# Order of the transposes on TensorE, of a bias and a norm in the drain, and of the last stores, in a one-core delta-rule transformer block

## The chip, the cores and the metric

The kernel runs on one core of one Trainium2 chip. The metric is the device time of one execution in microseconds (us), lower is better. Kernels are timed in several executions, and the median is given.

## What is computed

The input is `x` of shape 16 x 512 x 128 (16 sequences, 512 tokens, width 128), float32. One block of attention with a delta rule, a gated feed-forward part, a layer norm, and then a linear layer whose input is rounded to fp8:

```python
# attention, H = 16 heads of dk = 8
a = rmsnorm(x, ln1)
q, k = l2norm(silu(a @ Wq)), l2norm(silu(a @ Wk))      # per head
v, beta = silu(a @ Wv), sigmoid(a @ Wb)
# delta rule, over tokens: S += beta * k (v - S k)^T ; o = S q
h = x + o @ Wo
y = rmsnorm(h, ln2)
h = h + silu(y @ Wg) * (y @ Wu) @ Wd                   # Wg, Wu: 128 x 512
w = layernorm(x + h)
# linear layer
w_q = fp8_e4m3(clip(w / input_scale, -448, 448)) * input_scale
out = layernorm(w + w_q @ (W8 * weight_scale).T + bias)
```

## The kernel before

The 512 tokens of each sequence are cut into 16 segments of T = 32 tokens; a segment of all 16 sequences is 512 rows of width 128, held as 128 partitions x 4 x 128. All intermediate work is float32. One loop over the segments, written out, runs on all engines (`every_iteration`, `body(s, ...)`), each engine with its own list of steps; semaphores join them. It is a software pipeline: in iteration s VectorE (DVE) runs the scan of segment s, while other engines project segment s + 2, sum the read-out of s - 1, run the feed-forward part of s - 2, quantise for s - 3 and s - 4, and store s - 5. After the loop comes a drain, `last_segments(a, b, c, d)` with a, b, c, d = 12, 13, 14, 15.

The parts that matter here:

- **DVE** scans a segment in 56 slots (8 chunks of 7 operations); other work is put between slots: the steps of a reciprocal square root for all norms of the iteration in slots 1 to 14, two `gated` products `act <- gate * up` (L1462) at slots 36 and 39, `exponents` (`magic`, L1403) at slot 45. The next slot waits behind whatever stands before it.
- **GpSimd (POOL)** runs in each iteration the second half of the read-out product of the segment before (`read_out`, `qs_prod`, L304), `quantise`, `prepare` (waits for the norms), two `gated` products of its own (L1248), `clip` (L1231), `solve` (L356, L359), and the first half of the read-out product of s, which waits for the scan and for `exponents`.
- **TensorE (PE)** in iteration s: projections of s + 2; `sum_read_out(s-1, 0)` (L525, waits for `qs_prod`); one more projection and head sums; `add_residual_z(s-2)`; `sum_read_out(s-1, 1)`; `transpose_xq(s-4)` (L502) into `ps_g[0]`; `add_residual_h(s-1)` (L665: xr times the identity, the first product into the bank `ps_h`, to which `attention_out(s-1)` adds later); `transpose_y(s-2)` (L502) into `ps_g[1]`; four times `gate_up` (L541, L542), of which the first waits for `yT`; then `attention_out`, `transpose_xn`, `add_w_and_bias`, `linear`, `down`. The order in the queue is written out by hand.
- **ScalarE (ACT)** in iteration s, around the change: `scale_y(s-2)` (four ACTIVATE, L847, signals `y_ok`), `copy_xqT(s-4)` (L893), `copy_yT(s-2)` (L898, signals `yT_ok`), `copy_sums(s-1, 1)`, `scale_w(s-3)`, `silu_gate(s-2, 0)` and `(.., 1)`, `scale_xs(s-3)`, `scale_yout(s-5)`, `silu_gate(s-2, 2)` (L868), for which the DVE's `gated` at slot 36 waits.
- **Drain, GpSimd**: `gated(c, 0)`, `gated(c, 1)`, then `clip(b)` (needs xs of b), `quantise(b)` (needs `magic` of b), `add_bias_apart(b)` (L1269: `w1b <- w1 + bias`, needs w1 of b and r of a), and the same three for c. **Drain, PE**: after `down_alone(c)` comes `add_w1b_apart(b, ps_h)` (L665, needs that w1b, the squares of h of d, and r), then `transpose_y(d)`, `add_residual_z(d)` (needs z of c, the DVE's `add_z`), and `last_gate_up(d, 0)` (L639). **Drain, DVE**: `gated(c, 3)`, `exponents(b)`, `moments("r12")` (four BN_STATS and four BN_AGGR), `whole_norm("h15")` (ten small operations; waits for ACT's squares of h of d and gives ACT the factor for y of d), `add_z(c)` (L1430), `moments("z14")`, `last_norm("z14")`.
- **Stores**: the output of a segment goes out as R = 4 DMAs of 64 KB (`store_rows`, L290). SyncE (SP) issues those of segments 0 to 14; for the last one, both queues wait for `last_yout_ok` = 2 and take two DMAs each.

Of the kernel before, what the change touches and what calls it, by code (L numbers as in the profile page):

```python
# [53 lines left out]
def build(nc, x, Wq, Wk, Wv, Wb, Wo, ln1, ln2, Wg, Wu, Wd, W8, bias, iscale, wscale, out):  # L54
# [8 lines left out]
    NSEG = S // T  # L63
# [7 lines left out]
    R = P // T  # L71
# [18 lines left out]
    with ctx:  # L90
# [62 lines left out]
        xh, y = sb("xh", [P, J, D]), sb("y", [P, J, D])  # L153
# [88 lines left out]
        last_stored = sem("last_stored")  # L242
# [6 lines left out]
        def done(v):  # L249

            return max(0, min(v, NSEG))
# [34 lines left out]
        def store_rows(eng, n, src, rows, signal):  # L286

            for r in rows:
                dst = out.rearrange("(j r) t d -> r t j d", r=R)[r]
                eng.dma_start(dst[bass.ds(n * T, T), :, :], src[r * T:(r + 1) * T, :, :]).then_inc(signal, 16)  # L290
# [79 lines left out]
        def _(sp):  # L370
# [116 lines left out]
            for n in range(NSEG - 5, NSEG - 1):  # L487
                store(n)
            sp.wait_ge(last_yout_ok, 2)
            store_rows(sp, NSEG - 1, xh, range(R // 2), last_stored)  # L490
            sp.wait_ge(y_stored[0], NSEG // 2 * (16 * R))
            sp.wait_ge(y_stored[1], (NSEG // 2 - 1) * (16 * R))
            sp.wait_ge(last_stored, 16 * R)
# [3 lines left out]
        def _(pe):  # L497
# [217 lines left out]
            def add_residual_h(n, r_done):  # L715

                pe.wait_ge(xr_in[n % 2], (n // 2 + 1) * (16 * R))
                wait(pe, r_ok, r_done)
                wait(pe, h_ok, n)
                add(ps_h, xr[n % 2], True)  # L720
# [15 lines left out]
            def transpose_y(n):  # L736
                pe.wait_ge(y_ok, n + 1)
                wait(pe, act_ok, n * VC)
                transposes(ps_g[1], y, ident, ytr_ok)
# [9 lines left out]
            def body(s, par, pair_of, has):  # L749
                if has(2):  # L750
                    for i in range(3):
                        project(s + 2, i)
                if has(-1):
                    sum_read_out(s - 1, 0)
                if has(2):
                    project(s + 2, 3)
                    sum_heads(s + 2)
                if has(-2):
                    add_residual_z(s - 2)
                if has(-1):  # L760
                    sum_read_out(s - 1, 1)
                if has(-4):
                    wait(pe, qkv_ok, done(s + 3) * 5 - 3)
                    transpose_xq(s - 4, done(s - 2))
                if has(-1):
                    add_residual_h(s - 1, done(s - 4))
                if has(-2):
                    wait(pe, qkv_ok, done(s + 3) * 5 - 2)
                    transpose_y(s - 2)
                if has(-2):  # L770
                    for c in range(FC):
                        gate_up(s - 2, c, done(s - 3))
                if has(-1):
                    attention_out(s - 1)
                if has(3):
                    transpose_xn(s + 3, done(s - 1))
                if has(-4):
                    add_w_and_bias(s - 4, done(s))
                    linear(s - 4)
                if has(-2) and s < LAST:  # L780
                    down(s - 2)
# [55 lines left out]
        def _(sc):  # L837
# [162 lines left out]
            def last_yout_half(n):  # L1000

                sc.wait_ge(z_ok, n)
                sc.wait_ge(last_ok, last_end["r15"])
                i = last_at["r15"]
                for j in range(J // 2):
                    last = activation(xh[:, j, :], last_banks[0][:, j * P:(j + 1) * P], ACT.Identity, scale=last_rs[:, i, j:j + 1],
                                      bias=last_shift[:, i, j:j + 1])
                last.then_inc(last_yout_ok, 1)
                sc.wait_ge(last_yout_ok, 2)
                store_rows(sc, n, xh, range(R // 2, R), last_stored)  # L1010

            def last_squares(n, normed):

# [197 lines left out]
        def _(pool):  # L1211
# [16 lines left out]
            def clip(n):  # L1228

                pool.wait_ge(xs_ok, n + 1)  # L1230
                nc.gpsimd.tensor_scalar(xs[:], xs[:], FP8_MAX, -FP8_MAX, ALU.min, ALU.max).then_inc(quant_ok, 1)  # L1231
# [12 lines left out]
            def gated(n, c):  # L1244
                pool.wait_ge(silu_ok, n * FC + c + 1)
                pool.wait_ge(up_ok, n * PC + c + 1)
                wait(pool, wd_ok, n)
                tt(act[:, c, :], pool_gate[c][:], pool_up[c][:], ALU.mult).then_inc(pool_act_ok, 1)  # L1248
# [17 lines left out]
            def add_bias_apart(n):  # L1266
                pool.wait_ge(w1_ok, n + 1)
                wait(pool, r_ok, n - 1)
                tt(w1b[n % 2][:], w1[n % 2][:], bias_b[:].unsqueeze(1).broadcast_to([P, J, D]), ALU.add).then_inc(w1b_ok, 1)  # L1269
# [27 lines left out]
            def last_segments(a, b, c, d):  # L1297

                pool.wait_ge(scan_ok, d * SEG_OPS + 6 * SCAN_OPS)
                read_out_product(tt, d % 2, 1, 0, HALF // 2).then_inc(qs_ok, 1)  # L1300
                quantise(a)
                add_bias(a)
                add_residuals(c)
                gated(c, 0)
                gated(c, 1)
                clip(b)
                quantise(b)
                add_bias_apart(b)
                clip(c)
                quantise(c)  # L1310
                add_bias_apart(c)

            pool.wait_ge(u_ok, 1)
            scaled(tt, qn_rows[0], 0, rs_qk[:, 0]).then_inc(rows_ok, 1)
# [5 lines left out]
        def _(dve):  # L1320
# [215 lines left out]
            def whole_norm(name, ready, free):  # L1536
                for i in range(len(norm_steps(name))):
                    norm(name, i, ready, free)

            def last_segments(a, b, c, d):  # L1540

                dve.wait_ge(scan_ok, NSEG * SEG_OPS)
                read_out_product(V.tensor_tensor, d % 2, 1, HALF // 2, HALF // 2).then_inc(last_qs_ok, 1)
                moments("z13", z[b % 2], z_ok, b + 1)
                last_norm("z13")
                add_r(a)
                moments("r11", r[(a - 1) % 2], r_ok, a)
                gated(c, 2)
                gated(c, 3)
                exponents(b)  # L1550
                moments("r12", r[a % 2], r_ok, a + 1)
                whole_norm("h15", ((ssh_ok, d + 1),), ((y_ok, d),))
                add_z(c)
                moments("z14", z[c % 2], z_ok, c + 1)
                last_norm("z14")
                last_gated(d, 0)
                last_gated(d, 1)
                last_norm("r11", "r12")
                exponents(c)
                last_gated(d, 2)  # L1560
                last_gated(d, 3)
                moments("z15", tok_z, wd_ok, d + 1)
                last_norm("z15")
                moments("r13", tok_h, lin_ok, b + 1)
                last_quantise(d, 0)
                last_quantise(d, 1)
                moments("r14", tok_p, lin_ok, c + 1)
                last_norm("r13", "r14")
                last_moments()
                last_norm("r15")  # L1570
                last_yout(d)
# [88 lines left out]
```

## Time and profile before

| | us |
|---|---|
| median of 3 runs | 600.09 |
| lowest and highest of them | 595.47, 600.88 |
| the profiled execution, its own time | 600.45 |
| its span, first to last instruction | 598.7 |

Outside the span lie 1.75 us. Mean granted TensorE clock 0.936 of full speed. Busy shares of the span: DVE 89%, PE 82%, POOL 77%, ACT 69%. In iterations 6 to 13 an iteration takes 31.6 to 31.9 us; the drain begins at about 540 us. In a timeline row the columns are the start in us, the duration in us (for several merged instructions from the first start to the last end), the engine, the line, the operation, the output tile and its inputs, the shapes and the count; in brackets stands the idle time of the engine just before, and what ended it. The ends of matmuls are modelled, so from one PE row to the next the difference of the starts is the better measure.

### The profile page before, as it was taken

Reading aid. Unit: us, or ns where it says so; the run is one execution under the profiler, and the core shown is the slowest. Engines: PE = TensorE matmul, PEld = TensorE weight load, DVE = VectorE, ACT = ScalarE, POOL = GpSimd, SP = SyncE. Lnnn points to the kernel's source line nnn. Section 1 sums busy time; section 2 is a strip of 40 time slices with the busy share of each in tenths; the row PEclk is TensorE's granted clock in tenths of the full one; section 3 lists DMA queues with packets and bytes.
Section 4 is the critical chain, followed back from the end, with each engine's and each line's share of the span. In section 5 each row is a group of like instructions: output and inputs, shape, how many; then the busy total and the mean of one; then the engine's idle time right before and its main releaser. Section 6 shows DMA issues by size and latency. Waiting matters only on the chain.

```text
span 598.7 us, 9044 instructions
## 1 busy us (share of the span) xinstructions
PE 488.6 (82%) x2153; PEld 307.8 (51%) x2153; DVE 531.2 (89%) x1421; ACT 411.9 (69%) x1282; POOL 458.6 (77%) x334
## 2 busy tenths in 40 slices
PE   3654457979799989898989899898989788789881
PEld 1211334555555655564646465656555565648551
DVE  2589999999998999999999999999999999977666
ACT  4662343758669788888887878889696838274474
POOL 1008787896989998999899998999899989756430
PEclk9766677989999999999999999999999989799997
DMA  5856063543608071726364645536170803030112
GB/s 136 167 116 139 0 95 95 81 110 58 132 18 166 24 139 52 129 79 100 107 95 115 94 113 83 125 61 131 35 146 27 156 17 72 1 71 19 18 35 54
DMA packets 205716, 51.07 MB, mean 85 GB/s; under 512 B 163168, under 2 KB 205408, under 8 KB 205664
## 3 DMA queue, kind: packets, MB, share of 16 engines
q1 hardware_dynamic: 205088, 50.24, 41.3%
q8 instruction: 18, 0.29, 0.2%
q14 instruction: 34, 0.28, 0.2%
q10 hardware_dynamic: 576, 0.26, 0.2%
HBM read 27.93 MB, written 22.54 MB: 84 GB/s over the span
## 4 chain that ended last, share of the span: by engine, by line
DVE 41%; PE 31%; POOL 12%; issue 8%; ACT 6%; DMA 0%; ACTq 0%; DVEq 0%; POOLq 0%
PE ps_p L525 12%; DVE states L1502 11%; DVE outer_bank L1493 7%; DVE ws_prod L1486 7%; POOL qs_prod L304 6%; DVE scan_bank L1491 6%; PE ps_z L665 3%; POOL solve_tmp L356 2%; POOL wu_rows L359 2%; DVE act L1462 2%; PE ps_g L541 2%; PE ps_x L661 2%; PE ps_h L665 2%; PE ps_p L542 2%; PE ps_g L542 2%
## 5 line engine op out<-in xcount | busy, mean ns | idle before, releaser
L1502 DVE TENSOR_TENSOR states<-states,outer_bank 128x128 f32<-128x128 f32 x512 | 145.4, 284 | 11.6
L525 PE MATMUL ps_p<-qs_prod,ident 128*128 128x256 f32 x496 | 126.7, 413 | 34.2 <-POOL qs_prod L304 33.0
L304 POOL TENSOR_TENSOR qs_prod<-states,qn_rows 128x2048 f32<-128x2048 f32 (+1 forms) x32 | 142.9, 4486 | 3.6 <-DVE magic L1403 2.2
L525 PEld LDWEIGHTS ps_p<-qs_prod,ident 128*128 128x128 f32 x496 | 101.9, 209 | 68.2 <-POOL qs_prod L304 44.4
L1491 DVE TENSOR_REDUCE scan_bank<-ws_prod 128x64 f32<-128x576 f32 x128 | 97.2, 760 | 3.3
L1486 DVE TENSOR_TENSOR ws_prod<-scan_bank,states 128x512 f32<-128x512 f32 x128 | 88.4, 690 | 5.0
L1493 DVE TENSOR_TENSOR outer_bank<-scan_bank,kb_rows 128x512 f32<-128x512 f32 x128 | 89.1, 696 | 2.8
L359 POOL TENSOR_TENSOR wu_rows<-wu_rows,solve_tmp 128x768 f32<-128x768 f32 (+2 forms) x45 | 58.0, 1290 | 3.5
L1248 POOL TENSOR_TENSOR act<-pool_gate,pool_up 128x512 f32<-128x512 f32 x30 | 38.1, 1276 | 23.3 <-ACT pool_up L865 19.6
L696 PE MATMUL ps_z<-wd,act 128*128 128x128 f32 x448 | 53.1, 277 | 1.0 <-DVE act L1462 1.0
L356 POOL TENSOR_TENSOR solve_tmp<-pair,wu_rows 128x768 f32<-128x768 f32 (+2 forms) x45 | 48.3, 1072 | 5.5 <-DVE pair L1511 3.1
L696 PEld LDWEIGHTS ps_z<-wd,act 128*128 128x128 f32 x448 | 51.2, 192 | 1.6 <-DVE act L1462 1.5
L324 POOL TENSOR_TENSOR qn_rows<-raw,rs 128x512 f32<-128x512 f32 x16 | 23.2, 1449 | 34.4 <-DVE ws_prod L1630 34.4
L324 POOL TENSOR_TENSOR wu_rows<-raw,rs 128x512 f32<-128x512 f32 x15 | 21.8, 1450 | 27.4 <-DVE rs L1368 15.0
L1042 ACT ACTIVATE betaT<-ps_x 16x512 f32<-16x512 f32 x16 | 9.4, 586 | 47.0 <-PE ps_x L661 47.0
L502 PE MATMUL ps_x<-ident,xn 128*128 128x128 f32 x64 | 12.4, 326 | 34.4 <-ACT xn L847 20.3
L541 PE MATMUL ps_g<-yT,wg 128*128 128x512 f32 x60 | 32.2, 618 | 9.6 <-ACT yT L898 9.6
L1162 ACT ACTIVATE ws_prod<-wu_rows 128x512 f32<-128x512 f32 x15 | 17.2, 1146 | 22.3 <-POOL wu_rows L359 22.2
L343 POOL TENSOR_TENSOR pair_prod<-wu_rows,kb_rows 128x384 f32<-128x384 f32 (+2 forms) x45 | 31.3, 723 | 1.2
L856 ACT ACTIVATE o_lane<-ps_p 128x256 f32<-128x256 f32 x32 | 19.4, 607 | 16.5 <-PE ps_p L525 14.5
L541 PE MATMUL ps_x<-yT,wg 128*128 128x512 f32 x60 | 30.6, 592 | 0.0
L542 PE MATMUL ps_g<-yT,wu 128*128 128x512 f32 x60 | 30.6, 592 | 0.0
(221 smaller groups left out, 1141.6 us busy)
## 6 DMA issues: line engine op xcount, KB each, us to landing
d_qkv<-qkvT SPq DMA_DIRECT2D x48, 256.0 KB, 4.4
raw<-d_qkv SPq DMA_DIRECT2D x32, 384.0 KB, 3.8
xr<-in_L_attn_hidden_states SPq DMA_DIRECT2D x64, 64.0 KB, 2.0
d_o<-o_lane SPq DMA_DIRECT2D x16, 256.0 KB, 2.2
oT<-d_o SPq DMA_DIRECT2D x16, 256.0 KB, 3.1
xa<-in_L_attn_hidden_states SPq DMA_DIRECT2D x62, 64.0 KB, 2.3
out<-yout SPq DMA_DIRECT2D x60, 64.0 KB, 2.0
d_stat<-ssT SPq DMA_DIRECT2D x32, 32.0 KB, 2.1
```

The source lines that it names most:

```text
L304: return tensor_tensor(qs_prod[half][:, :, cols].rearrange("p k (t s v) -> p t s v k", s=SL, v=DK), states[:, t0:t0 + count].rearrange("p ...
L324: return tt(dst[:, :, :, 0:DK], raw[:, which].rearrange("p s d t -> p t s d"), per_token(r), ALU.mult)
L356: tt(tmp, coef.unsqueeze(4).broadcast_to(shape), wc[:, :, j:j + 1].broadcast_to(shape), ALU.mult).then_inc(solve_ok, 1)
L359: tt(wc[:, :, j + 1:C], wc[:, :, j + 1:C], tmp, ALU.subtract).then_inc(solve_ok, 1)
L525: last = mm(ps_o, ident[:], qs_prod[half][:, k, :], start=(k == 0), stop=(k == DK - 1))
L541: mm(to_gate[:], wg[:, c * P:(c + 1) * P], yT[:], start=True, stop=True)
L542: mm(to_up[:], wu[:, c * P:(c + 1) * P], yT[:], start=True, stop=True).then_inc(gu_ok, 1)
L696: last = mm(ps_z[:, j * P:(j + 1) * P], act[:, c, j * P:(j + 1) * P], wd[:, c, :], start=False, stop=(j == J - 1 and c == FC - 1))
L1486: V.tensor_tensor(ws_prod[par][:, t0:t0 + C, :, :, 0:DK], w_chunks[:, c % 2 * C:c % 2 * C + C].unsqueeze(3).broadcast_to([P, C, SL, DK, DK ...
L1491: V.tensor_reduce(nu, ws_prod[par][:, t0:t0 + C], AX_X, ALU.add).then_inc(scan_ok, 1)
L1493: V.tensor_tensor(outer.rearrange("p c (s v k) -> p c s v k", s=SL, v=DK), nu.unsqueeze(4).broadcast_to([P, C, SL, DK, DK]), kb_rows[par][ ...
L1502: V.tensor_tensor(states[:, t0 + i, :], states[:, (t0 + i - 1) % T, :], outer[:, i, :], ALU.subtract).then_inc(scan_ok, 1)
```

## The change

Four edits. On PE, `transpose_y(s-2)` and its waits stand ahead of `add_residual_h(s-1)` in every iteration in which both run (s = 2 to 15). On GpSimd, in the drain, `add_bias_apart` stands ahead of `clip` and `quantise`, for b and for c. On DVE, in the drain, the norm of h of the last segment stands ahead of the moments of r of segment 12. Of the twelve DMAs with which the last three segments leave (13, 14 and 15), SP issued ten and ACT two; now SP issues nine and ACT three.

```diff
--- before.py
+++ after.py
@@ -487,7 +487,7 @@
             for n in range(NSEG - 5, NSEG - 1):
                 store(n)
             sp.wait_ge(last_yout_ok, 2)
-            store_rows(sp, NSEG - 1, xh, range(R // 2), last_stored)
+            store_rows(sp, NSEG - 1, xh, range(1), last_stored)
             sp.wait_ge(y_stored[0], NSEG // 2 * (16 * R))
             sp.wait_ge(y_stored[1], (NSEG // 2 - 1) * (16 * R))
             sp.wait_ge(last_stored, 16 * R)
@@ -762,11 +762,11 @@
                 if has(-4):
                     wait(pe, qkv_ok, done(s + 3) * 5 - 3)
                     transpose_xq(s - 4, done(s - 2))
-                if has(-1):
-                    add_residual_h(s - 1, done(s - 4))
                 if has(-2):
                     wait(pe, qkv_ok, done(s + 3) * 5 - 2)
                     transpose_y(s - 2)
+                if has(-1):
+                    add_residual_h(s - 1, done(s - 4))
                 if has(-2):
                     for c in range(FC):
                         gate_up(s - 2, c, done(s - 3))
@@ -1007,7 +1007,7 @@
                                       bias=last_shift[:, i, j:j + 1])
                 last.then_inc(last_yout_ok, 1)
                 sc.wait_ge(last_yout_ok, 2)
-                store_rows(sc, n, xh, range(R // 2, R), last_stored)
+                store_rows(sc, n, xh, range(1, R), last_stored)
 
             def last_squares(n, normed):
 
@@ -1303,12 +1303,12 @@
                 add_residuals(c)
                 gated(c, 0)
                 gated(c, 1)
+                add_bias_apart(b)
                 clip(b)
                 quantise(b)
-                add_bias_apart(b)
+                add_bias_apart(c)
                 clip(c)
                 quantise(c)
-                add_bias_apart(c)
 
             pool.wait_ge(u_ok, 1)
             scaled(tt, qn_rows[0], 0, rs_qk[:, 0]).then_inc(rows_ok, 1)
@@ -1548,8 +1548,8 @@
                 gated(c, 2)
                 gated(c, 3)
                 exponents(b)
+                whole_norm("h15", ((ssh_ok, d + 1),), ((y_ok, d),))
                 moments("r12", r[a % 2], r_ok, a + 1)
-                whole_norm("h15", ((ssh_ok, d + 1),), ((y_ok, d),))
                 add_z(c)
                 moments("z14", z[c % 2], z_ok, c + 1)
                 last_norm("z14")
```

## Rows read from the trace of the kernel before

**Rows 1.** Timeline, PE and ACT, iteration 9, around the change (columns as told above)

```profile
330.63 1.26 ACT L847 ACTIVATE y<-h,rs 128x128 f32<-128x128 f32 x4
331.64 1.08 PE L665 MATMUL ps_h<-xr,ident 128*128 128x512 f32 x2
...
332.56 0.60 PE L502 MATMUL ps_g<-ident,y 128*128 128x128 f32 x4
333.84 1.12 PE L541 MATMUL ps_g<-yT,wg 128*128 128x512 f32 x2 [0.69 <-ACT yT L898]
```

**Rows 2.** Timeline, DVE idle before the first gated product, iterations 3, 4, 15

```profile
149.44 0.69 DVE L1462 TENSOR_TENSOR act<-gate,ps_g 128x512 f32<-128x512 f32 x1 [0.63 <-ACT gate L868]
182.40 0.69 DVE L1462 TENSOR_TENSOR act<-gate,ps_g 128x512 f32<-128x512 f32 x1 [1.00 <-ACT gate L868]
...
534.29 0.69 DVE L1462 TENSOR_TENSOR act<-gate,ps_g 128x512 f32<-128x512 f32 x1 [2.81 <-ACT gate L868]
```

**Rows 3.** Waits from 190 to 507 us: us in total, times, longest

```profile
DVE act L1462 <- ACT gate L868: 2.1, 6, 0.8
```

**Rows 4.** Windows, iteration 9: length, busy PE, PEld, DVE, ACT, POOL, PE clock, DMA

```profile
316.89:348.51 31.62, 28.84 (x135) 18.24 (x135) 30.01 (x74) 26.74 (x89) 29.47 (x22) 1.00 0.53 110
```

**Rows 5.** Timeline, ACT and PE, iterations 3 and 15

```profile
139.95 1.26 ACT L847 ACTIVATE y<-h,rs 128x128 f32<-128x128 f32 x4
140.74 1.02 PE L665 MATMUL ps_h<-xr,ident 128*128 128x512 f32 x2
...
524.20 0.60 ACT L893 ACTIVATE xqT<-ps_g 128x512 bf16<-128x512 bf16 x1 [2.84 <-PE ps_g L502]
```

**Rows 6.** Timeline, POOL, iteration 2 and the end of iteration 9

```profile
114.32 1.27 POOL L1248 TENSOR_TENSOR act<-pool_gate,pool_up 128x512 f32<-128x512 f32 x1 [1.40 <-ACT pool_up L865]
...
348.51 9.08 POOL L304 TENSOR_TENSOR qs_prod<-states,qn_rows 128x2048 f32<-128x2048 f32 x2 [0.36 <-DVE magic L1403]
```

**Rows 7.** Timeline, all engines, the drain from 555 to 570 us

```profile
555.16 1.27 POOL L1248 TENSOR_TENSOR act<-pool_gate,pool_up 128x512 f32<-128x512 f32 x1 [1.22 <-ACT pool_gate L864]
...
559.76 0.86 DVE L1418 BATCH_NORM_STATS2 last_stats<-r 128x6 f32<-128x128 f32 x4
559.93 0.61 POOL L1236 TENSOR_SCALAR magic<-magic 128x512 f32<-128x512 f32 x1 [2.41 <-DVE magic L1403]
...
560.48 0.23 ACT L847 ACTIVATION_READ_ACCUMULATOR hh<-ps_h 128x1 f32 x1
...
560.95 0.15 DVE L1381 TENSOR_SCALAR scan_bank<-sumsq 128x4 f32<-128x4 f32 x1
...
562.94 1.28 ACT L847 ACTIVATE y<-h,rs 128x128 f32<-128x128 f32 x4 [2.23 <-DVE rs L1368]
...
563.44 0.69 DVE L1430 TENSOR_TENSOR z<-ps_z,xh 128x512 f32<-128x512 f32 x1 [0.53 <-PE ps_z L589]
...
564.50 1.13 PE L665 MATMUL ps_h<-w1b,ident 128*128 128x512 f32 x2 [1.10 <-POOL w1b L1269]
...
567.62 1.02 PE L639 MATMUL ps_g<-yT,wg 128*128 128x512 f32 x2
...
569.60 0.69 DVE L1411 TENSOR_TENSOR act<-pool_gate,ps_g 128x512 f32<-128x512 f32 x1 [1.95 <-PE ps_g L640]
```

**Rows 8.** Timeline of the DMA issues at the end

```profile
592.19 3.72 SPq L290 DMA_DIRECT2D out<-yout  x8
...
594.91 0.90 ACTq L290 DMA_DIRECT2D out<-xh  x2
595.96 0.93 SPq L290 DMA_DIRECT2D out<-xh  x2
```

**Rows 9.** Windows, one microsecond of the end (columns as in rows 4)

```profile
596.00:597.00 1.00, 0.00 (x0) 0.00 (x0) 0.00 (x0) 0.00 (x0) 0.00 (x0) 0.50 0.90 204
```

**Rows 10.** Timeline, PE, start of the read-out sum in iterations 4 and 5

```profile
161.81 5.41 PE L525 MATMUL ps_p<-qs_prod,ident 128*128 128x256 f32 x16 [3.29 <-POOL qs_prod L304]
...
194.78 3.72 PE L525 MATMUL ps_p<-qs_prod,ident 128*128 128x256 f32 x16 [1.31 <-POOL qs_prod L304]
```

## The prediction

> **What bounds the kernel now.** I read the chain that ended last first, over a middle iteration and over the drain. In the middle it goes in a ring through the engines: the DVE's slot 45 lets GpSimd begin the read-out product, PE sums it, does its adds and transposes, waits for ScalarE's copy yT, runs the gate and up products, ScalarE makes the third silu, and the DVE's gated product at slot 36 closes the ring. Then I read, in the timeline and the waits, what the DVE stands still for. From iteration 3 to 15 that is only ever this gated product: 0.63 and 1.00 in iterations 3 and 4, 2.81 in iteration 15 [rows 2], and between them 2.1 us in six waits, the longest 0.83 in iteration 5 [rows 3]; the other five (7, 9, 11, 13, 14) share the rest, some 0.26 each. In 6, 8, 10 and 12 it never waits. By windows it is busy 30.0 of 31.6 us in a middle iteration [rows 4], and the remaining 1.6 are the gaps between small dependent operations. So the ring over PE and the DVE's own work are nearly equally long, and a shorter ring is worth what the DVE waits for it, no more.
>
> **Part 1, transpose_y ahead of the add.** The same instructions run. Let T be the start of the add. Now the transposes start at T + 0.92 (331.64 to 332.56) and the gate product 1.28 later (332.56 to 333.84), PE being idle for 0.69 of it [rows 1]. With the order changed the add fills that idle time, but it is longer than it. By starts the add takes 0.92 where its row says 1.08, so modelled ends are 0.16 late, and the transposes take 0.60 - 0.16 = 0.44. The gate product then comes 0.44 + 0.92 = 1.36 after the transposes begin, and not 1.28. Were y there at T, the relief would be 0.92 + 1.28 - 1.36 = 0.84. But ACT ends y at 330.63 + 1.26 = 331.89, 0.25 after T [rows 1]; with 0.04 for the signal the relief is 0.55. This is a new wait. Behind it stand the add, the gate products and attention_out, which all wait for y in either order, save the add. The edit turns into a loss only where y comes more than 0.84 after T, and then of no more than 1.36 - 1.28 = 0.08 an iteration. In iterations 2 and 3 y ends 0.47 after T (141.21 against 140.74 [rows 5]), so the relief is 0.33. In iteration 15 ACT, which makes y just ahead of xqT, was idle for 2.84 before xqT [rows 5]: y is early, the relief 0.84. Iterations 13 and 14 look like it.
>
> What the DVE gets of this:
> - Iteration 2: the DVE doesn't wait, but GpSimd does, 1.40 us for pool_up [rows 6]. Its chain through solve to the read-out product comes 0.33 sooner, and the ring of iteration 3 with it.
> - Iteration 3: 0.33 + 0.33 against a wait of 0.63: all of it, 0.63.
> - Iterations 4 and 5: waits of 1.00 and 0.83, relief 0.55 each: 1.10.
> - The five short waits: all, 1.30 in sum. Half of the relief is lost there, as the DVE has become the bound. In 6, 8, 10 and 12 all of it is lost.
> - Iteration 15: 2.81 against 0.84: 0.84.
>
> Sum 3.87. Bounds: GpSimd's read-out product now waits only 0.36 for the DVE [rows 6], so with the DVE 0.26 faster GpSimd is itself close to late; if that takes back the 1.30, 2.6 remain. If in some executions the ring is longer (a low clock), the most is the full relief of all fourteen: 2 x 0.33 + 9 x 0.55 + 3 x 0.84 = 8.1.
>
> **Part 2, bias first on GpSimd.** PE's product with w1b waits 1.10 us for GpSimd's L1269, which stands behind quantise(b), and that behind the DVE's magic, for which GpSimd idles 2.41 us [rows 7]. After the change the bias starts when gated(c, 1) ends, at 555.16 + 1.27 = 556.43, its w1 being ready by then. It is the same kind of operation, so it takes 1.27 and ends at 557.7. Behind it clip(b) starts later, by less than 1.27, inside the idle 2.41: hidden. PE's product starts when down_alone(c) is through, 564.50 - 1.10 = 563.40; its other condition, ACT's squares, is met at 560.48 + 0.23 = 560.71. Late next is y of segment 15: ready at 562.94 + 1.28 + 0.04 = 564.26, where PE arrives at 563.40 + 0.92 = 564.32, just in time. So PE runs on to the gate products, and 567.62 becomes 566.52 [rows 7]. Gain 1.10. From there to the moments of z15 the chain is PE's own row of products without a gap, and all behind follows. The swap for segment 14 lies off the path: 0. Bounds: 0.5, if y or z (next part) is late, and 1.10.
>
> **Part 3, the norm h15 first.** The DVE stands still until ACT's squares are there and starts the norm at 560.75 instead of 560.95: y comes 0.2 sooner, which PE can't use. The moments of r12, 560.95 - 559.76 = 1.19, go behind the norm, which took 562.90 - 560.95 = 1.95. So add_z starts at 560.75 + 1.95 + 1.19 = 563.89 instead of 563.44 [rows 7] and is done at about 564.62. On PE add_residual_z wants it at 564.32 + 0.44 = 564.76: in time by 0.14. The norm of z14 follows 0.45 later; the next gated product now waits 1.95 for PE [rows 7], and 1.95 - 1.10 - 0.45 leaves 0.40. I take 0, with -0.45 (all of the delay on PE) and +0.2 as bounds.
>
> **Part 4, stores 9 to 3.** SP issues the eight DMAs of yout in 3.72 us without a gap, 0.465 each, and comes to its two of xh only at 595.96, while ACT began its two at 594.91 [rows 8]. The last issue is SP's second, at 596.42. After the change the last is SP's only one, at 595.96; ACT's third begins at 594.91 + 0.90 = 595.81, before it. Gain 0.46 by issue. In that microsecond the DMA engines are 90% busy [rows 9] and the same bytes come denser, so I take 0.40; bounds 0 and 0.46. The Trainium skill (DMA: Bandwidth & Descriptors, Rules for kernel authors) says that spreading DMAs over queues gives no bandwidth, as all run on the same 16 engines, and saves issue time alone. By that rule, with engines at 90% taken as full, the part is worth 0 and the sum 5.0; by the issue rows it is 0.46.
>
> **Sum.** 3.87 + 1.10 + 0 + 0.40 = 5.4 us. From the profiled execution, 600.45 (span 598.7 and 1.75 outside), this makes 595.1. That execution stands 0.36 above the median of 600.09, so for a median I say **594.7**.
>
> **The rivals.**
> - *The DVE or GpSimd is the bound wherever the wait is short.* The 1.30 and part of iterations 3 to 5 are lost, and z is late in part 3. For it: DVE 30.0 busy of 31.6 [rows 4], 0.36 of slack on GpSimd [rows 6]. Gain 2.0 + 0.5 + 0.2: 597.4. Chance 0.24.
> - *The ring binds more than in this execution.* The runs shown lie 5.4 us apart, more than most of these terms; where a low clock makes the ring longer, each iteration gives its full relief, up to 8.1 + 1.5 = 9.6. Half way from the forecast, 7.5: 592.6. Against: at full clock four iterations have no wait. Chance 0.15.
> - *Slower, through the clock.* PE ends its work sooner and then waits longer for qs_prod. After 3.29 us of idling the sum took 5.41, begun at 1.2 GHz; after 1.31 it took 3.72, at 2.4 GHz [rows 10]. In the eight middle iterations (5 to 12) PE waits there less than in iteration 5, and will wait up to 0.55 longer. If that were enough to drop the clock, each would lose 1.69 and have the 0.55 as cover: 1.14 x 8 = 9.1, less the 2.6 + 1.5 gained elsewhere: 605.1. It decides from an idle time between 1.31 and 3.29, which the middle should not reach. Chance 0.05.
> - *Nothing measurable:* the ring hidden and the drain's gain given back by z: 599.5. Chance 0.06.
>
> **How the numbers follow.** The forecast case, gains of 3.9 to 6.6, has the other 0.50; its own range is 593.5 to 596.2. The full range reaches into both neighbours, 591.8 to 598.0, and leaves out some 0.2. Faster by over 1% (about what a measurement can tell from no change; below 594.1) takes the second rival and four tenths of the forecast case: 0.36. Slower by over 1% is the clock rival, 0.05. The rest, 0.59, is within 1%.
>
> **What would show it.** Part 1: PE's 0.69 ahead of the gate product is gone in all fourteen iterations; in the middle PE idles 0.2 to 0.3 ahead of the transposes of y, in 13 to 15 not. The DVE waits 0 in iteration 3, about 0.4 and 0.3 in 4 and 5, nothing from 6 to 14, about 2.0 in 15. Part 2: the 1.10 on w1b is gone. Part 3: the DVE idles 0.9 ahead of the norm; a PE wait on z would be the mis-step. Part 4: nine SP issues in a row, then one landing. The forecast is wrong if the DVE keeps its short waits, if GpSimd's products become what PE waits for in their place, or if the sum after qs_prod takes 5.4 us in more iterations than now.

## The result and the profile after

| | before | after |
|---|---|---|
| median, us (runs) | 595.9 (6) | 588.98 (6) |
| lowest and highest | 595.41, 600.88 | 588.1, 589.95 |
| profiled execution, its span | 600.45, 598.7 | 589.95, 587.9 |

The ratio is 0.9856, 95% interval [0.9826, 0.9886]: 1.2% faster by the medians, and clear of no change. The forecast was 594.7 in 591.8 to 598.0. The direction held, the size did not, and two things are in the miss of 5.7. These six runs of before lie in two groups, four near 596 and two near 600.5; the forecast started from a median of three that fell into the upper one, where six give 595.9 (4.2 of the miss). And the gain, median to median, is 6.9 and not 5.4 (1.5 of it). The second is smaller than it looks, as the profile that was read had more waits to win than the usual execution; the experiments take this apart.

The page of the kernel after, its head, busy times and chain:

```profile
span 587.9 us, 9044 instructions
...
PE 487.2 (83%) x2153; PEld 307.8 (52%) x2153; DVE 527.0 (90%) x1421; ACT 411.4 (70%) x1282; POOL 459.3 (78%) x334
...
DVE 64%; PE 16%; issue 10%; ACT 4%; POOL 4%; DMA 0%; DVEq 0%; ACTq 0%; POOLq 0%
```

In before the same view gave DVE 41%, PE 31% and POOL 12%. The chain now runs through the DVE for 64% of the span; the ring through PE no longer closes last in the middle.

Timeline of the kernel after, PE in iteration 9, answering to [rows 1]:

```profile
326.69 0.63 PE L502 MATMUL ps_g<-ident,y 128*128 128x128 f32 x4 [0.18 <-issue]
327.15 1.02 PE L665 MATMUL ps_h<-xr,ident 128*128 128x512 f32 x2
328.01 1.11 PE L541 MATMUL ps_g<-yT,wg 128*128 128x512 f32 x2
```

The 0.69 ahead of the gate product is gone. PE idles 0.18 ahead of the transposes; the profile names no releaser, but ACT's y (L847) ended at 326.58, 0.11 before they start. The products begin 328.01 - 326.69 = 1.32 after the transposes. Part 1 does what it was read to do. The waits of the DVE for the gated product, answering to [rows 2, 3] (timeline, then the view of waits from 190 to 507 us):

```profile
493.66 0.69 DVE L1462 TENSOR_TENSOR act<-gate,ps_g 128x512 f32<-128x512 f32 x1 [0.95 <-ACT gate L868]
524.89 0.69 DVE L1462 TENSOR_TENSOR act<-gate,ps_g 128x512 f32<-128x512 f32 x1 [0.66 <-ACT gate L868]
```
```profile
DVE act L1462 <- ACT gate L868: 1.0, 1, 1.0
```

The two waits shown are those of iterations 14 and 15; from iteration 3 to 13 none is left. Windows from one `magic` to the next, two of before (beginning in iterations 8 and 9), then one of after (columns as in rows 4):

```profile
315.93:347.55 31.62, 28.84 (x136) 18.24 (x135) 29.95 (x76) 26.74 (x89) 29.75 (x23) 1.00 0.50 101
347.55:379.40 31.85, 29.17 (x139) 18.56 (x138) 30.33 (x77) 27.05 (x92) 29.28 (x21) 1.00 0.50 99
```
```profile
310.61:341.86 31.25, 28.89 (x136) 18.25 (x136) 29.84 (x77) 26.79 (x89) 29.55 (x22) 1.00 0.50 101
```

This is where the forecast's mechanism fails. An iteration without a wait was to keep its length and one with a wait of 0.26 to lose 0.26. But the first window lost 0.37, and the second, in which the DVE waits for nothing, stands against 31.36 at its place in the kernel after (341.86 to 373.22), 0.49 less. Of the 0.37, 0.26 is the wait itself. Some 0.1 more comes because the rows of consecutive DVE operations overlap by that much when nothing is waited for: from `magic` to the gated product it is 341.93 - 315.93 = 26.00 in before and 336.25 - 310.61 = 25.64 in after. The 0.49 is another matter, and its reason shows at slot 45. Timelines of the kernel before, DVE and POOL, at `magic` of iterations 8 and 9:

```profile
315.93 0.42 DVE L1403 TENSOR_SCALAR magic<-xs_round 128x512 int32<-128x512 int32 x1
316.02 0.91 POOL L359 TENSOR_TENSOR wu_rows<-wu_rows,solve_tmp 128x256 f32<-128x256 f32 x1
...
341.93 0.69 DVE L1462 TENSOR_TENSOR act<-gate,ps_g 128x512 f32<-128x512 f32 x1 [0.26 <-ACT gate L868]
...
347.42 0.73 POOL L359 TENSOR_TENSOR wu_rows<-wu_rows,solve_tmp 128x256 f32<-128x256 f32 x1
347.55 0.88 DVE L1403 TENSOR_SCALAR magic<-xs_round 128x512 int32<-128x512 int32 x1
```

And of the kernel after in iteration 9:

```profile
341.86 0.42 DVE L1403 TENSOR_SCALAR magic<-xs_round 128x512 int32<-128x512 int32 x1
341.93 0.93 POOL L359 TENSOR_TENSOR wu_rows<-wu_rows,solve_tmp 128x256 f32<-128x256 f32 x1
342.83 4.55 POOL L304 TENSOR_TENSOR qs_prod<-states,qn_rows 128x2048 f32<-128x2048 f32 x1
```

When `magic` starts first, it takes 0.42 and GpSimd's last `wu_rows` 0.92. When `wu_rows` has started first it takes 0.73, and `magic` lasts until 0.28 after its end: 347.42 + 0.73 + 0.28 = 348.43 = 347.55 + 0.88. Without a wait `magic` is ahead by some 0.1; a wait of 0.26 turns the order round and costs the DVE another 0.46. The Trainium skill (SBUF — State Buffer, Who interferes with whom) says that VectorE and GpSimd share one pair of ports as an exclusive lock, taken for a whole instruction by whoever issues first, and that `tensor_scalar` can be a form that needs it. The rows fit that: who starts first decides, and the end of the later one hangs on the end of the earlier.

The line view of L1403 from 60 to 540 us, before, then after:

```profile
L1403 DVE TENSOR_SCALAR magic<-xs_round 128x512 int32<-128x512 int32 x13 | 9.3, 713 | 0.0
```
```profile
L1403 DVE TENSOR_SCALAR magic<-xs_round 128x512 int32<-128x512 int32 x13 | 5.9, 454 | 0.0
```

The drain of the kernel after, timeline, answering to [rows 7]:

```profile
546.98 1.27 POOL L1269 TENSOR_TENSOR w1b<-w,bias_b 128x512 f32<-128x512 f32 x1
551.33 0.17 DVE L1381 TENSOR_SCALAR scan_bank<-sumsq 128x4 f32<-128x4 f32 x1 [0.90 <-ACT hh L847]
553.83 1.02 PE L665 MATMUL ps_h<-w1b,ident 128*128 128x512 f32 x2
554.40 0.66 DVE L1430 TENSOR_TENSOR z<-ps_z,xh 128x512 f32<-128x512 f32 x1
557.00 1.02 PE L639 MATMUL ps_g<-yT,wg 128*128 128x512 f32 x2
558.97 0.69 DVE L1411 TENSOR_TENSOR act<-pool_gate,ps_g 128x512 f32<-128x512 f32 x1 [0.40 <-PE ps_g L640]
```

PE no longer waits for w1b, the DVE idles 0.90 ahead of the norm as told, z is there without a wait, and the wait left at L1411 is the 0.40 of the forecast. Part 2 has also made a new collision of the same kind, with another GpSimd operation. Timeline of the kernel after, POOL and DVE:

```profile
563.34 0.65 POOL L1231 TENSOR_SCALAR xs<-xs 128x512 f32<-128x512 f32 x1
563.43 0.84 DVE L1403 TENSOR_SCALAR magic<-xs_round 128x512 int32<-128x512 int32 x1
```

Again it ends 0.28 after GpSimd's operation (563.34 + 0.65 + 0.28 = 564.27); in the drain of before this `magic` took 0.42. It costs nothing here: the DVE waits 1.06 for PE at its next gated product, where it waited 1.45. The DMA issues at the end, answering to [rows 8]:

```profile
581.55 3.71 SPq L290 DMA_DIRECT2D out<-yout  x8
...
584.27 1.41 ACTq L290 DMA_DIRECT2D out<-xh  x3
585.31 0.46 SPq L290 DMA_DIRECT2D out<-xh  x1
```

From ACT's first issue to the end of the span it was 598.7 - 594.91 = 3.79 and is 587.9 - 584.27 = 3.63.

### The profile page after: what moved, and what is told of

Its sections match the earlier page's. It is cut to its first block, busy times and chain, and to the rows that moved or that the text cites. A ratio compares the mean times of both kernels' runs of the same rounds, so it can differ in the third digit from the quotient of the medians.

```text
span 587.9 us, 9044 instructions
## 1 busy us (share of the span) xinstructions
PE 487.2 (83%) x2153; PEld 307.8 (52%) x2153; DVE 527.0 (90%) x1421; ACT 411.4 (70%) x1282; POOL 459.3 (78%) x334
## 4 chain that ended last, share of the span: by engine, by line
DVE 64%; PE 16%; issue 10%; ACT 4%; POOL 4%; DMA 0%; DVEq 0%; ACTq 0%; POOLq 0%
DVE states L1502 18%; DVE ws_prod L1486 12%; DVE outer_bank L1493 11%; DVE scan_bank L1491 9%; PE ps_p L525 4%; DVE act L1462 3%; POOL qs_prod L304 2%; DVE scan_bank L1474 2%; DVE scan_bank L1357 1%; PE ps_z L665 1%; PE ps_z L696 1%; PE ps_x L661 1%; PE ps_g L541 1%; DVE magic L1403 1%; PE ps_p L542 1%
## 5 line engine op out<-in xcount | busy, mean ns | idle before, releaser
L525 PE MATMUL ps_p<-qs_prod,ident 128*128 128x256 f32 x496 | 122.5, 404 | 29.5 <-POOL qs_prod L304 28.2
L525 PEld LDWEIGHTS ps_p<-qs_prod,ident 128*128 128x128 f32 x496 | 99.2, 203 | 62.3 <-POOL qs_prod L304 39.5
L359 POOL TENSOR_TENSOR wu_rows<-wu_rows,solve_tmp 128x768 f32<-128x768 f32 (+2 forms) x45 | 59.3, 1317 | 3.5
L696 PE MATMUL ps_z<-wd,act 128*128 128x128 f32 x448 | 56.0, 286 | 4.7 <-DVE act L1462 4.7
L696 PEld LDWEIGHTS ps_z<-wd,act 128*128 128x128 f32 x448 | 54.1, 201 | 5.2 <-DVE act L1462 5.2
L542 PE MATMUL ps_p<-yT,wu 128*128 128x512 f32 x60 | 30.6, 592 | 0.0
```

What stands on the lines that cost most here:

```text
L359: tt(wc[:, :, j + 1:C], wc[:, :, j + 1:C], tmp, ALU.subtract).then_inc(solve_ok, 1)
L525: last = mm(ps_o, ident[:], qs_prod[half][:, k, :], start=(k == 0), stop=(k == DK - 1))
L542: mm(to_up[:], wu[:, c * P:(c + 1) * P], yT[:], start=True, stop=True).then_inc(gu_ok, 1)
L696: last = mm(ps_z[:, j * P:(j + 1) * P], act[:, c, j * P:(j + 1) * P], wd[:, c, :], start=False, stop=(j == J - 1 and c == FC - 1))
```

## Experiments

Theory A: each wait that makes `magic` late costs twice, once as the wait and once as the hold-up by GpSimd. Theory B, the rival: a late `magic` costs nothing of its own; the waits and the operations' own work are the whole account, and `magic` is long for another reason. (In the expectations the letters A and B also name each run's own two rivals; each text says which.) Times are medians, ratios are to the kernel before, timed beside each.

**The kernel before, once more** (no edit):

> The kernel before, unchanged, profiled once more; its runs lie in two groups, near 595.7 and near 600.5. In the first profile the DVE's magic (L1403, slot 45) takes 0.88 to 0.92 us in the eight iterations in which the DVE has waited for its gated product (3, 4, 5, 7, 9, 11, 13, 14) and 0.42 in the others. Theory A: the long ones are those that begin while a GpSimd operation of solve (L356, L359) is in flight, and go on until that ends plus about 0.29; this profile shows the same rule, whatever the group. Theory B: the length has nothing to do with GpSimd; then long ones stand without such a wait ahead of them. If the time is near 595.7, the profile should show what the other group pays: by both theories a stretch at 1.2 GHz more in the first iterations or in 14 and 15.

It took 596.14, span 594.1. The DVE waited 0.27 or 0.28 in iterations 5, 7, 9, 11, 13, then 1.05 in 14 and 1.22 in 15, and nothing in 3. `magic` took 0.88 to 0.90 in 5, 7, 9, 11, 13 and 14, 0.70 in 4, 0.42 in 3, 6, 8, 10, 12: long where the DVE had waited, and 0.42 where it had not, with two exceptions. In iteration 4 it began inside GpSimd's `solve_tmp` without a wait. In iteration 15 it took 0.42 in spite of the wait of 1.22, as only 0.08 of the GpSimd operation in flight was left. The waits of iterations 3 and 4 of the first profile are not in every execution.

**Part 1 alone:**

```diff
-                if has(-1):
-                    add_residual_h(s - 1, done(s - 4))
                 if has(-2):
                     wait(pe, qkv_ok, done(s + 3) * 5 - 2)
                     transpose_y(s - 2)
+                if has(-1):
+                    add_residual_h(s - 1, done(s - 4))
```

> Only the order on PE is changed (transposes of y ahead of the add). Forecast's theory: 3.9 us less than before. Theory A (each removed wait of the DVE also removes 0.47 of a lengthened magic, seven of them): 3.9 + 3.3 = 7.2 less in a run like the first profile, magic 0.42 in iterations 3 to 13. Theory B: 3.9, magic unchanged at 0.9 in half of the iterations.

589.54, ratio 0.989 [0.9846, 0.9935], 6.6 us less than the 596.11 of before beside it: near A's 7.2, not the 3.9 of the forecast. `magic` took 0.42 in every iteration, and one wait is left, 0.83 in iteration 15. The line view of L1403, 60 to 540 us:

```profile
L1403 DVE TENSOR_SCALAR magic<-xs_round 128x512 int32<-128x512 int32 x13 | 5.4, 419 | 0.0
```

So an edit on PE alone shortened an operation of the DVE that it does not touch. **Parts 2 to 4 alone** (the rest of the diff above):

> The edits of the drain and of the stores without that on PE. Forecast: 1.10 + 0 + 0.40 = 1.5 us less than before. By the comparison of the two profiles: 1.2 for parts 2 and 3 and 0.16 for the stores, 1.4. If the main loop had nothing to do with the surplus, this run would have to show 3 us or more.

594.75, ratio 0.9977 [0.9958, 0.9996], 1.4 us for a forecast of 1.50. Waits and long `magic` stand as in the kernel before. **The kernel after, once more:**

> The changed kernel, unchanged, beside the others on one chip: 588.1 to 590.0. If the parts add up, before (596.1) less part 1 alone (6.6) less parts 2 to 4 (1.35) gives 588.2; if the drain's gain is worth less once part 1 is in, 589.0 to 589.5.

589.0, ratio 0.9858 [0.9807, 0.9908], span 586.3: 7.6 us less than before, where the two halves alone gave 6.6 + 1.4 = 8.0. The line view of L1403, 60 to 540 us, of before once more, then of after once more:

```profile
L1403 DVE TENSOR_SCALAR magic<-xs_round 128x512 int32<-128x512 int32 x13 | 8.5, 656 | 0.0
```
```profile
L1403 DVE TENSOR_SCALAR magic<-xs_round 128x512 int32<-128x512 int32 x13 | 5.4, 419 | 0.0
```

So there are two pairs of profiles, and the account of both is:

| us | profiles of the result | the pair run again |
|---|---|---|
| DVE's waits for the gated product | 6.6 to 1.6: 5.0 | 3.6 to 0.5: 3.1 |
| `magic`, 13 times | 9.3 to 5.9: 3.4 | 8.5 to 5.4: 3.1 |
| drain, from `exponents(b)` to the end | 39.28 to 37.89: 1.4 | 39.22 to 37.96: 1.3 |
| rest (the start-up, and the 0.1 beside each wait) | 1.0 | 0.3 |
| span | 10.8 | 7.8 |

This is an account and not yet a cause. To get at the cause, `magic` of the kernel after was made late by other means, with the waits left away.

**A small operation ahead of slot 45, or behind it.** One 128x4 operation more an iteration on the DVE, in SBUF, at slot 41 or at slot 50 (the cut is shortened: the operation stands in a function of its own, with a semaphore):

```diff
+                    if slot == 41:          # or 50
+                        V.tensor_scalar(pad_out[:], pad_in[:], 1.0, None, ALU.mult)
                     if slot == EXPONENT_SLOT and has(-3):
```

> The changed kernel with one more small DVE operation (128x4, a copy into a tile of its own, some 0.15 us) in each iteration at slot 41, between the norms and magic. Theory A: magic comes late against GpSimd's solve, takes 0.9 again in iterations 3 to 14, and each iteration costs 0.15 + 0.47 = 0.62 us: 31.25 becomes 31.87, in all about 8 us more than the changed kernel (589.0), so 597. Theory B: 0.15 x 16 = 2.4 more: 591.4, magic at 0.42.

> The control for the padded kernel: the same small DVE operation in each iteration, but at slot 50, behind magic and ahead of the next norms, from which GpSimd's solve is timed too. Theory A: DVE and GpSimd move together, magic stays at 0.42 in iterations 3 to 13, and the cost is that of the operation alone, 0.15 to 0.3 us x 16 = 2.4 to 4.8 more than the changed kernel: 591.4 to 593.8. Theory B (the length of magic has nothing to do with where the DVE stands against GpSimd): as with the operation ahead, 597.7.

Ahead: 597.68, ratio 1.0019 [0.9998, 1.0039], near A's number. Behind, meant as the control: 625.45, ratio 1.0463 [1.0418, 1.0508], which neither theory had. The pad is itself held. Timelines, DVE and POOL, of the pad ahead and of the pad behind:

```profile
311.94 0.56 DVE L1624 TENSOR_SCALAR pad_out<-pad_in 128x4 f32<-128x4 f32 x1
...
314.61 0.73 POOL L361 TENSOR_TENSOR wu_rows<-wu_rows,solve_tmp 128x256 f32<-128x256 f32 x1
314.86 0.76 DVE L1405 TENSOR_SCALAR magic<-xs_round 128x512 int32<-128x512 int32 x1
```
```profile
328.56 4.55 POOL L306 TENSOR_TENSOR qs_prod<-states,qn_rows 128x2048 f32<-128x2048 f32 x1
330.29 2.85 DVE L1624 TENSOR_SCALAR pad_out<-pad_in 128x4 f32<-128x4 f32 x1
333.04 0.69 DVE L1495 TENSOR_TENSOR outer_bank<-scan_bank,kb_rows 128x512 f32<-128x512 f32 x1
```

The operation on four elements a partition took 2.85 us, until `qs_prod` ended (328.56 + 4.55 = 333.11, the pad at 333.14). That makes the hold-up plain, but spoils both as a test of lateness, as the pad ahead lost some 0.4 of its own as well.

**The same operation in PSUM,** in four free columns of `scan_bank`, at slot 41 and at slot 50:

> The kernel after, with one 128x4 operation more per iteration on the DVE at slot 41, ahead of magic, that reads and writes PSUM (some 0.15 us). Theory A (a magic that starts while a GpSimd operation on SBUF is in flight lasts until that operation ends; the pad in PSUM is not held itself): magic starts 0.15 or more later than in the kernel after, falls behind the start of GpSimd's last wu_rows and takes 0.88 to 0.93 in place of 0.42 in most iterations; cost 16 x 0.15 + some 12 x 0.48 = 8.2, so 597.2 (595 to 599). Theory B (a late magic costs nothing of its own; only the operation itself counts): 589.0 + 2.4 = 591.4 (590.5 to 592.3).

> The same 128x4 operation in PSUM at slot 50, behind magic. Both theories: it has its own 0.15 us in 16 iterations, 2.4, so 591.4 (590.5 to 593), magic stays at 0.42, and the pad itself takes one short time in all iterations. If instead every small DVE operation behind slot 45 is held by GpSimd's qs_prod, in PSUM too, it takes 2.8 us as the one in SBUF did, and the kernel comes near 625.

589.28, ratio 0.9881 [0.9859, 0.9903], and 589.75, ratio 0.9874 [0.9854, 0.9894]. Both theories missed both runs: in PSUM the pad took 0.16 each time and was never held, and it moved nothing. An iteration stayed at 31.27. The operation ahead did not make `magic` late, so this pair says nothing on A against B; it shows that the SBUF operands, not the instruction, were what got held.

**A chain of four in PSUM,** each waiting for the one before, which does take time (shortened; `into` and `out` are the two PSUM pieces, changing places):

```diff
+                    if slot == 41:          # or 50
+                        for i in range(4):  # 3 in the next pair
+                            dve.wait_ge(pad_ok, 4 * s + i + 1)
+                            V.tensor_scalar(into, out, 1.0, None, ALU.mult).then_inc(pad_ok, 1)
```

> The kernel after, with a chain of four dependent 128x4 operations in PSUM per iteration at slot 41, ahead of magic. Own cost C an iteration is that of the run with the same chain at slot 50 (some 0.4 to 0.9). Theory A (a magic that starts behind the start of GpSimd's last wu_rows lasts until that operation ends): magic comes 0.4 or more later, takes 0.7 to 0.93 in most iterations, and the kernel takes 3 to 7 us more than with the chain behind magic. Theory B (lateness costs nothing of its own): magic 0.42, and the two places agree within 1.5 us.

> The same chain at slot 50, behind magic. Both theories: magic stays at 0.42, and the time is 589.0 plus 16 C, 595 to 603.

Ahead: 599.19, ratio 1.0047 [1.0031, 1.0063]; behind: 598.32, ratio 1.0031 [1.0018, 1.0043]. The difference of 0.9, with runs that overlap, is B's number (within 1.5) and not A's (3 to 7). The rows said why A had sized it wrongly: with four ahead `magic` began so late that only 0.24 of `wu_rows` was left, and took 0.53. By A's rule the end of `magic` is then fixed by GpSimd, so a chain of three ahead must cost what four cost, while behind it must be cheaper. **A chain of three:**

> The kernel after, with a chain of three dependent 128x4 operations in PSUM per iteration at slot 41, ahead of magic. The chain of four cost 0.54 an iteration behind magic (31.79 against 31.25), and its members start 0.20 apart, so three cost 0.34 by themselves. Theory A (magic ends 0.28 behind the end of GpSimd's last wu_rows, wherever in it it starts): magic takes 0.7 to 0.75, the iteration takes the same 31.92 as with four ahead, and the kernel 598 to 599.5. Theory B (only the chain's own length counts): 31.6 an iteration, 0.20 x 16 = 3.2 less than with four ahead, 595.5 to 596.3, magic 0.42.

> The same chain of three at slot 50, behind magic. Both theories: magic 0.42, 31.25 + 0.34 = 31.6 an iteration, and 598.3 (with four behind) less 3.2: 595.1 (594 to 596).

598.04, ratio 0.9999 [0.9973, 1.0024], and 595.47, ratio 0.9962 [0.9937, 0.9988]. A window from `magic` to `magic` and the DVE's and POOL's rows at the end of it or near, three ahead:

```profile
379.72:411.68 31.96, 28.91 (x137) 18.27 (x136) 30.51 (x80) 26.81 (x89) 29.43 (x22) 1.00 0.49 99
```
```profile
411.39 0.73 POOL L361 TENSOR_TENSOR wu_rows<-wu_rows,solve_tmp 128x256 f32<-128x256 f32 x1
411.68 0.73 DVE L1405 TENSOR_SCALAR magic<-xs_round 128x512 int32<-128x512 int32 x1
```

Four ahead:

```profile
380.30:412.21 31.91, 28.88 (x136) 18.25 (x135) 30.43 (x80) 26.79 (x90) 29.39 (x22) 1.00 0.47 95
```
```profile
411.74 0.72 POOL L361 TENSOR_TENSOR wu_rows<-wu_rows,solve_tmp 128x256 f32<-128x256 f32 x1
412.21 0.53 DVE L1405 TENSOR_SCALAR magic<-xs_round 128x512 int32<-128x512 int32 x1
```

Three behind, then four behind:

```profile
378.05:409.67 31.62, 28.91 (x137) 18.28 (x136) 30.18 (x80) 26.81 (x89) 29.57 (x22) 1.00 0.49 102
```
```profile
410.18:441.96 31.78, 28.90 (x137) 18.27 (x136) 30.30 (x80) 25.64 (x82) 29.54 (x22) 1.00 0.46 91
```

Behind, the third and the fourth member differ by 0.16. Ahead, 31.96 with three and 31.91 with four: the fourth is free, as the hold-up gives back what it takes. The chain of three costs 0.34 more an iteration ahead than behind, and 0.31 of this is `magic` itself, 0.73 in place of 0.42. The medians of ten runs each differ by 2.6, less than the 3.7 between the expectations (598.75 and 595.1): in 2 of the 12 middle iterations `magic` took 0.53 ahead, and in 2 it took 0.89 behind. Lateness of `magic` against GpSimd is a cost of its own: theory A, with its size set by what is left of `wu_rows`. What no run did is the reverse, to take the collision out of the kernel before and leave its waits; that the hold-up was worth 3.1 there rests on the account above and on part 1 alone.

**Parts 3 and 4, one at a time.** The kernel after with the moments of r12 ahead of the norm again, and with the stores split 10 to 2 again:

```diff
+                moments("r12", r[a % 2], r_ok, a + 1)
                 whole_norm("h15", ((ssh_ok, d + 1),), ((y_ok, d),))
-                moments("r12", r[a % 2], r_ok, a + 1)
```
```diff
-            store_rows(sp, NSEG - 1, xh, range(1), last_stored)
+            store_rows(sp, NSEG - 1, xh, range(R // 2), last_stored)
-                store_rows(sc, n, xh, range(1, R), last_stored)
+                store_rows(sc, n, xh, range(R // 2, R), last_stored)
```

> The changed kernel with the norm of h of segment 15 behind the moments of r12 again. Forecast's theory: part 3 is worth 0, so no difference from the changed kernel, within 0.3 us; y is ready at the same moment at which PE arrives. Rival: the norm ahead is what lets PE run on without a wait for y: 0.2 to 0.5 us slower. Other rival: the moments ahead of add_z cost; 0.4 us faster.

> The changed kernel with the last stores split ten to two again. Forecast's theory: 0.40 us slower than the changed kernel, bound above 0.46. By the rule that all DMAs share 16 engines, and by the first two profiles (3.79 us from ACT's first issue to the end before, 3.63 after): 0.0 to 0.2.

589.7, ratio 0.9864 [0.9823, 0.9905], and 589.25, ratio 0.9857 [0.9815, 0.9899]; neither can be told from the kernel after by its time. One trace of each gives a number for the stretch concerned. From the last L1462 of the DVE to the moments of z15 it is 568.13 - 549.55 = 18.58 without part 3 and 566.24 - 547.73 = 18.51 with it: part 3 is worth 0.07. From those moments to the end of the span it is 586.8 - 566.59 = 20.21 without part 4 and 586.3 - 566.24 = 20.06 with it: 0.15.

**What is left in iterations 14 and 15.** There PE waits about 4 us for `qs_prod` and then sums at first at 1.2 GHz (granted clock 0.50, below). Twelve, and then four, products without use were put into that wait:

```diff
+                if s in (14, 15):
+                    pe.wait_ge(silu_ok, (s - 2) * FC)
+                    for i in range(4):      # 12 in the first
+                        mm(ps_x[:], ident[:], wg[:], start=True, stop=True)
                 if has(-1):
                     sum_read_out(s - 1, 0)
```

> The kernel after, with twelve 128x512 products without use into the bank ps_x ahead of the read-out sum in iterations 14 and 15, where PE waits 4.4 and 3.9 us for qs_prod. Theory A (the wait for the gated product that is left at the end comes from the read-out sum at 1.2 GHz after that wait): the sum takes 3.7 in place of 4.9 to 6.5, the wait of iteration 15 (0.55 to 0.66, in some executions also 1 us and a long magic in 14) goes: 587.8 (586.8 to 588.6). Theory B (the sum's clock is not set by PE's own idling, or the ring has another late member): no change, 589.0 (588.4 to 589.8).

> As in the run with twelve products, but with four 128x512 products (eight records of 0.436 us, 3.5 us) in the waits of 4.4 and 3.9 us for qs_prod in iterations 14 and 15. Theory A (what is left of the wait comes from the sum at 1.2 GHz): the sum takes 3.6 in place of 5.1 to 6.5 in both, the waits of 0.55 to 0.95 for the gated product in 14 and 15 go, and the kernel takes 588.2 (587.2 to 588.7). Theory B (no clock, another late member): 589.0 (588.5 to 589.8) with the wait left.

Twelve: 597.2, ratio 1.0001 [0.9987, 1.0015]. The sum did take 3.62, as expected, but the kernel missed both theories: the products were sized wrongly: twenty-four records of 0.436 are 10.46 us, in a wait of 4.4. Four: 587.83, ratio 0.9855 [0.9838, 0.9871], inside A's range. The sum of iteration 14 (timeline and window) in the kernel after:

```profile
472.53 6.47 PE L525 MATMUL ps_p<-qs_prod,ident 128*128 128x256 f32 x16 [4.37 <-POOL qs_prod L304]
```
```profile
472.50:475.50 3.00, 2.97 (x7) 2.43 (x8) 2.97 (x10) 0.00 (x0) 3.00 (x1) 0.50 0.02 7
```

And with four products:

```profile
468.71 3.60 PE L756 MATMUL ps_x<-wg,ident 128*128 128x512 f32 x8
473.27 3.72 PE L525 MATMUL ps_p<-qs_prod,ident 128*128 128x256 f32 x16 [0.96 <-POOL qs_prod L304]
```
```profile
473.30:476.30 3.00, 3.00 (x14) 2.66 (x15) 2.97 (x11) 0.00 (x0) 3.00 (x1) 1.00 0.07 19
```

The granted clock is 1.00 in place of 0.50, and the waits of iterations 14 and 15 are gone. **The kernel after and the version with four products side by side:**

> The kernel after, unchanged, beside the version with four products: 589.0 (588.4 to 589.6) under both theories.

> The version with four products. Theory A (what is left of the wait in iterations 14 and 15 is the read-out sum at 1.2 GHz, 0.5 to 1.5 us by execution): 1.0 us (0.5 to 1.6) below the kernel after of the same call. Theory B: within 0.3 of it.

589.78 (589.62 to 589.9), ratio 0.988 [0.9863, 0.9898], and 587.93 (587.61 to 588.97), ratio 0.9853 [0.9835, 0.987]. The four runs of the one lie above the four of the other, by 1.85 between the medians, more than A's 1.0 (0.5 to 1.6): a version that beats both kernels. In the profile of the kernel after the DVE waits for the gated product 0.75 in iteration 14 and 0.64 in 15, 1.4 in sum, and `magic` takes 5.9 (the 0.88 of iteration 14 in it). With four products there is no such wait up to iteration 15, and `magic` takes 5.5. The two together are 1.8: the hold-up again, which A had left out. The view of waits of the kernel after, 60 to 540 us:

```profile
DVE act L1462 <- ACT gate L868: 1.4, 2, 0.7
```

## Why the prediction was wrong, and where it was right

- **The step that failed** is "a shorter ring is worth what the DVE waits for it, no more", and with it "in 6, 8, 10 and 12 all of it is lost". Each short wait also put `magic` behind `wu_rows`, worth 0.46 more: 3.1 to 3.4 us in all, that stand in no term of the sum. On the pair run again the forecast's own terms give 3.0 for the waits (next point) and 1.5 for parts 2 to 4, 4.5 in all, and 7.8 went: the missing term is the 3.1 of `magic`. The view of waits can't show it, as a held operation counts as busy. It was in sight all the same: GpSimd's 0.36 for the DVE [rows 6] was taken for GpSimd's slack. It is the trace of the collision, GpSimd done and waiting for a `magic` that it had itself held up. The kernel after has no such gap in iterations 5 to 13; there and in before the read-out product starts 0.96 to 0.98 after `magic` begins, short or long. A long `magic` thus sets back the DVE's scan, and not the ring, so the next iteration needs no wait. That is why waits came in every second iteration, a pattern that the forecast used and did not explain.
- **The method for the waits held on an ordinary execution.** Put to the before run again, it gives 5 x 0.27 for the short ones, 0.84 of 1.05 and 0.84 of 1.22: 3.0, and 3.1 went. In the profile that was read it gave 3.87, and 5.0 went. The terms mis-sized there: iterations 4 and 5, forecast 1.10, in which the whole 1.83 went (the sum of iteration 4 had begun after 3.29 of idling [rows 10] in before, which belongs to that execution), and iteration 15, forecast 0.84 of 2.81, where 2.15 went. Iteration 14 kept a wait of 0.95 in this execution, behind a sum of 6.47 whose first 3 us ran at half clock, and none in the other.
- **Part 1's own mechanics**: right, but for small sizes. PE's 0.69 is gone; the new idle time ahead of the transposes is 0.16 to 0.18 in iterations 4 to 11, where 0.2 to 0.3 was told, and nothing from 12 on, told for 13.
- **Part 2**, forecast 1.10: right, within 0.1. L639 comes 1.2 sooner after `exponents(b)` (567.62 - 559.42 = 8.20 against 557.00 - 550.01 = 6.99), and parts 2 to 4 together are worth 1.4.
- **Part 3**, forecast 0: right within 0.07. **Part 4**, forecast 0.40: right in sign, mis-sized; 0.15 to 0.16. By the rows before the last issue comes 0.46 sooner, but the one DMA of SP takes 2.2 to land where the two took 1.9 (median).
- **The level**, 4.2 of the miss, and no fault of the mechanism. 595.1 was worked out from an execution of 600.45 and set beside a median of three. Their lowest, 595.47, was the sign that most executions lie 4 us lower.
- **The rivals.** "The DVE or GpSimd is the bound wherever the wait is short" was right on what bounds, and wrong that the gain is lost by it. "The ring binds more" gave 592.6, the nearest number, by luck: its reason, a low clock, is not what the runs showed. "Slower, through the clock": in the middle the sum stays at 3.72 after an idle time of some 0.36; not seen there. In iterations 14 and 15 of both kernels the sum is slow after a wait of some 4 us, and the four products show what that costs the kernel after: 1.85.

## What to carry to other kernels

A short wait can cost more than its length when it changes which of two engines starts first on something that they share. Compare the durations of the same instruction in iterations with and without the wait, before pricing the wait. An idle time of GpSimd "for the DVE" beside a DVE operation that is twice as long as its twins may be a collision and no slack, as it was here. When a profile is subtracted from, look first at whether its own time belongs to the lower or the upper of the runs shown.

## What the runs showed that was not expected

- A 128x4 DVE operation with SBUF operands took 2.85 us, held by a GpSimd product; the same in PSUM took 0.16 in every iteration. The SBUF form at slot 50 made the kernel 36 us slower.
- One independent operation of 0.16 on the DVE cost nothing measurable in 16 iterations (589.28 and 589.75 against 589.0), while the fourth of a dependent chain cost 0.16: the first does not add up with the rows' durations, and the chain does. The rows of consecutive DVE operations overlap by some 0.1, which fits; the reason was not tested further.
- A held `magic` ends 0.27 to 0.29 behind the end of GpSimd's operation, whatever was left of it, and so took 0.53, 0.73, 0.76 or 0.88; with 0.1 or less left it took its own 0.42 or 0.43. It costs up to 0.46, most when it is late by least.
- Four products without use, 3.60 us in a wait, brought the sum that follows from 6.30 (iteration 14) and 5.41 (iteration 15) to 3.72, and the kernel 1.85 lower.
